# Gated cross-attention with a quantized feed-forward layer: scores 14 fills ahead, the turn behind P times V, and weights in halves

**Trace summary.** How to read it: one execution, slowest core, us unless ns; L and a number is a source line. 1 busy time by engine, 2 the same in 40 slices (tenths; PEclk the granted TensorE clock), 3 DMA queues, 4 the chain that set the end, 5 groups by cost and what they waited for, 6 DMA issues and landing times.

```text
span 235.4 us, 4642 instructions
## 1 busy us (share of the span) xinstructions
PE 213.7 (91%) x1760; PEld 127.5 (54%) x1760; DVE 168.9 (72%) x327; ACT 125.5 (53%) x241; POOL 129.7 (55%) x148
## 2 busy tenths in 40 slices
PE   0959999997997999999999999999969998999981
PEld 0435555663554555555655655344746664676661
DVE  4887858999799759759785862623774768664864
ACT  2015755953655358557655955346834752754430
POOL 5942514499399089954278300218644698648440
PEclk9967999997999799999999999799999999999997
DMA  6899001101022013014032121121222002002022
GB/s 178 265 362 322 15 0 47 42 15 37 16 73 97 3 54 122 13 52 125 28 99 71 45 76 67 52 92 58 65 90 69 1 0 91 3 0 89 4 89 89
DMA packets 19783, 17.75 MB, mean 75 GB/s; under 512 B 4016, under 2 KB 19248, under 8 KB 19760
## 3 DMA queue, kind: packets, MB, share of 16 engines
q1 hardware_dynamic: 19760, 17.44, 23.4%
HBM read 11.02 MB, written 6.42 MB: 74 GB/s over the span
## 4 chain that ended last, share of the span: by engine, by line
PE 69%; DVE 16%; POOL 5%; issue 5%; ACT 2%; DMA 1%; POOLq 1%; SPq 0%; DVEq 0%; ACTq 0%
PE ps L656 20%; PE ps L699 14%; PE ps L722 12%; PE ps L669 10%; DVE neg_max L498 7%; PE ps L765 5%; PE ps L672 4%; DVE nm_parts L510 2%; POOL f_lo L386 2%; PE ps L683 2%; PE ps L686 2%; DVE stats L536 1%; POOL x_sb L342 1%; POOL u_n L339 1%; DVE fu L609 1%
## 5 line engine op out<-in xcount | busy, mean ns | idle before, releaser
L420 ACT ACTIVATE p_t<-ps 128x512 f32<-128x512 f32 x128 | 70.5, 598 | 55.1 <-PE ps L672 55.1
L656 PE MATMUL ps<-km,qn 32*128 32x512 f32 x256 | 91.1, 671 | 8.8 <-POOL qn L307 5.8
L498 DVE TENSOR_REDUCE neg_max<-ps 128x2 f32<-128x512 f32 x128 | 80.9, 684 | 24.3 <-PE ps L656 24.0
L669 PE MATMUL ps<-qm,c_sb 32*128 32x512 f32 x256 | 92.1, 657 | 0.5 <-ACT p_t L420 0.5
L656 PEld LDWEIGHTS ps<-km,qn 32*128 32x128 f32 x256 | 35.2, 199 | 25.9 <-DVE neg_max L498 12.4
L722 PE MATMUL ps<-w_exp,w_gu 128*128 128x512 f16 x192 | 46.5, 387 | 2.9 <-DVE w_exp L547 1.8
L672 PE MATMUL ps<-max_t,sel 4*128 4x256 bf16 x256 | 43.0, 270 | 0.0
L386 POOL TENSOR_TENSOR f_lo<-fu,f_hi 128x512 fp32r<-128x512 f32 x23 | 29.3, 1276 | 24.1 <-ACT f_hi L438 24.1
L300 POOL TENSOR_SCALAR km<-c_sb,mask 128x256 f32<-128x256 f32 x32 | 15.9, 508 | 44.3 <-PE ps L656 42.8
L669 PEld LDWEIGHTS ps<-qm,c_sb 32*128 32x128 f32 x256 | 34.1, 189 | 2.7 <-issue 1.8
L672 PEld LDWEIGHTS ps<-max_t,sel 4*128 4x128 bf16 x256 | 20.7, 95 | 25.9 <-issue 20.8
(11 more groups left out here) (65 smaller groups left out, 199.5 us busy)
## 6 DMA issues: line engine op xcount, KB each, us to landing
u_scr<-u_sb SPq DMA_DIRECT2D x32, 128.0 KB
u_n<-u_scr SPq DMA_DIRECT2D x16, 128.0 KB
r_n<-r_scr SPq DMA_DIRECT2D x16, 128.0 KB
out_x<-p_t SPq DMA_DIRECT2D x16, 128.0 KB, 1.8
x_sb<-in_x SPq DMA_DIRECT2D x3, 512.0 KB, 7.7
c_sb<-in_ctx SPq DMA_DIRECT2D x3, 512.0 KB, 8.6
w_all<-in_L_ffn_gate_w SPq DMA_DIRECT2D x1, 768.0 KB, 9.1
w_all<-in_L_ffn_up_w SPq DMA_DIRECT2D x1, 768.0 KB, 9.5
```

The costliest lines, as they stand in the source:

```text
L420: nc.scalar.activation(p_t[:, b % 2, i, :], ps[:, PS_ST + n % BANKS, :], ACT.Exp, scale=DH ** -0.5).then_inc(exp_ok, 1)
L498: nc.vector.tensor_reduce(neg_max[:, b % 2, at:at + PAR], ps[:, s_bank(n), :].rearrange("p (e l) -> p e l", e=PAR), axis=AX.X, op=ALU.max, ...
L656: nc.tensor.matmul(ps[:, s_bank(n), :], qn[rows, b % 2, P * t:P * (t + 1)], km[rows, b % 2].rearrange("p e l -> p (e l)"), start=True, sto ...
L669: nc.tensor.matmul(ps[:, bank, :], c_sb[rows, b, P * t:P * (t + 1)], qm[rows, b % 4].rearrange("p e l -> p (e l)"), start=True, stop=False)
```

**Starting point.**

- time of the profiled execution: 237.19 us
- its span: 235.4 us
- TensorE busy (matmul): 213.7 us, 91%
- VectorE busy: 168.9 us, 72%
- ScalarE busy: 125.5 us, 53%
- GpSimd busy: 129.7 us, 55%
- granted TensorE clock, 14 to 25 us: 0.69
- the same, 55 to 65 and 75 to 85 us: 0.83 each
- chain that ended last, by engine: TensorE 69%, VectorE 16%, GpSimd 5%, issue 5%

**Reference program.**

```python
# x, ctx: (16, 128, 256); 8 heads of 16 rows each
def xattn(q, k, v, gamma):
    qk = einsum('bhdq,bhdl->bhql', qh, kh) / sqrt(16)
    sm = softmax(qk, axis=-1)                       # over 256 columns
    return gamma * einsum('bhql,bhdl->bhdq', sm, vh).reshape(16, 128, 256)

def quantized_matmul(x, w, scale):
    return (x @ w.astype(float8_e4m3fn).astype(x.dtype)) * scale

x = x + tanh(g_xattn) * xattn(layernorm(x), ctx, ctx, gamma)
h = layernorm(x)
fuse = silu(quantized_matmul(h, gate_w, gate_scale)) * quantized_matmul(h, up_w, up_scale)  # 256 -> 768
x = x + tanh(g_ffn) * quantized_matmul(fuse, down_w, down_scale)                            # 768 -> 256
```

**Patch.** The scores run 14 fills ahead instead of 12, and the row group of a transposed score follows from that distance (`ASIDE`), so that scores and transposed scores issued side by side still lie two groups apart. In the sixth fill's place TensorE does P times V first and the turn second, and ScalarE saves P times V there too, ahead of the two copies of the turn, instead of at the batch's end. VectorE's split of the maxima comes behind the first reduction of the next batch, and its other work between batches behind the second. The weights are rounded in six halves, one in each of six batches, instead of three wholes. The first batch's scores are issued as far as fill 10, then the turn, then fills 11 to 13.

```diff
-LEAD = 12
+LEAD = 14
+ASIDE = (LEAD + 2) % 4
+HALF = HT * I // 2
 # GpSimd
-            def rounded(m):
-                raw, exp = w_all[:, m], w_exp[:, m]
-                to = wd[:].rearrange("p t n -> p (t n)") if m == WD else w_gu[:, m]
-                pool.wait_ge(w_exp_ok, m + 1)
+            def rounded(k):
+                m, part = k // 2, slice(HALF * (k % 2), HALF * (k % 2 + 1))
+                raw, exp = w_all[:, m, part], w_exp[:, m, part]
+                to = wd[:].rearrange("p t n -> p (t n)")[:, part] if m == WD else w_gu[:, m, part]
+                pool.wait_ge(w_exp_ok, k + 1)
                 nc.gpsimd.tensor_tensor(raw, raw, exp, ALU.add).then_inc(w_sum, 1)
...
-                if b in (4, 6, 8):
-                    rounded((b - 4) // 2)
+                if 2 <= b < 8:
+                    rounded(b - 2)
 # ScalarE
                     exps(b, i)
+                    if i == 5 and b > 0:
+                        u_save(b - 1)
                     if i == 5 and b + 1 < NB:
                         max_out(b + 1)
                         v_out(b + 1)
...
-                if b > 0:
-                    u_save(b - 1)
 # VectorE
-            def binades(m):
-                raw, exp = w_all[:, m], w_exp[:, m]
+            def binades(k):
+                m, part = k // 2, slice(HALF * (k % 2), HALF * (k % 2 + 1))
+                raw, exp = w_all[:, m, part], w_exp[:, m, part]
...
-            for b in range(NB):
-                for i in range(FILLS):
-                    reduce_max(b, i)
-                split_max(b)
+            def between(b):
                 if b == 0:
...
                 if b in (0, 3, 7):
                     stats_group({0: 2, 3: 3, 7: 4}[b])
-                if b in (4, 5, 6):
-                    binades(b - 4)
+                if 1 <= b < 7:
+                    binades(b - 1)
...
+            for b in range(NB):
+                for i in range(FILLS):
+                    reduce_max(b, i)
+                    if i == 0 and b > 1:
+                        split_max(b - 1)
+                    if i == 1 and b > 0:
+                        between(b - 1)
+                if b in (0, NB - 1):
+                    split_max(b)
+            between(NB - 1)
 # TensorE
-                t, g = i // NG, (i + 2) % NG          # scores_t
+                t, g = i // NG, (i + ASIDE) % NG
...
-                            i = NG * t + (g + 2) % NG  # weighted
+                            i = NG * t + (g - ASIDE) % NG
...
-            for n in range(LEAD - 1):
+            for n in range(LEAD - 3):
                 scores(n)
             turn(0)
             pe.wait_ge(sel_ok, 4)
-            scores(LEAD - 1)
+            for n in range(LEAD - 3, LEAD):
+                scores(n)
...
                     if i == 4:
+                        if b > 0:
+                            weighted(b - 1)
                         if b + 1 < NB:
                             turn(b + 1)
-                        if b > 0:
-                            weighted(b - 1)
...
-                        pe.wait_ge(w_ok, 3)
+                        pe.wait_ge(w_ok, 6)
```

More of the change, by code:

```diff
@@ L325, in _ @@
             nc.gpsimd.memset(v_t[:].rearrange("p s t h c -> p (s t h) c")[:, :, 0:1], 1.0).then_inc(consts, 1)
-            def rounded(m):
-                raw, exp = w_all[:, m], w_exp[:, m]
-                to = wd[:].rearrange("p t n -> p (t n)") if m == WD else w_gu[:, m]
-                pool.wait_ge(w_exp_ok, m + 1)
+            def rounded(k):
[3 more added lines that the diff above has]
+                pool.wait_ge(w_exp_ok, k + 1)
                 nc.gpsimd.tensor_tensor(raw, raw, exp, ALU.add).then_inc(w_sum, 1)
-                pool.wait_ge(w_sum, m + 1)
+                pool.wait_ge(w_sum, k + 1)
                 nc.gpsimd.tensor_tensor(to, raw, exp, ALU.subtract).then_inc(w_ok, 1)
@@ L518, in binades @@
                                         ALU.bitwise_and).then_inc(w_and, 1)
-                v.wait_ge(w_and, m + 1)
+                v.wait_ge(w_and, k + 1)
                 nc.vector.tensor_scalar(exp, exp, E4M3_MIN_EXP, E4M3_MAGIC,
```

**Estimate beforehand.** TensorE was taken to set the pace while scores and their transposed copies run together, with VectorE's lateness costing 6.9 us. The sum was 234.4 - 6 (stalls recovered) + 1.2 (later start) = 229.6 us, range 227.0 to 233.0.

**After the run.** Slower: a run takes 1.4% more time than it did.

The changed kernel took 238.92 us in the median of 11 runs (237.07 to 241.29), against 235.79 us of the kernel before in the same series: ratio 1.0142, 95% interval 1.0087 to 1.0198. A second series gave 238.81 us and a ratio of 1.0128 (1.0069 to 1.0188). By these ratios the change made the kernel slower by about 3 us; 229.6 us was forecast. The ratios count fast runs alone, which leaves out 26 of the 38 runs that the kernel before had in the two later series; over all its 48 runs on record its median is 238.23 us, so that the size of the loss, 0.3% to 1.4%, depends on how its spread is counted.

The account below looks back on a forecast made before the run.

Parts of the forecast that it names:

- VectorE's lateness made the five long batches of the kernel before: Between 46.21 and 93.79 us: five batches take 47.58 us instead of 40.65 because VectorE is late, 6.9 us lost.
- VectorE has 1.2 us of weight work per batch, and six of the 6.9 us come back: VectorE, six batches: halved weight items of about 1.2 us make 6.9 us of work in 8.13; some 6 us saved.
- a batch with both keeps a stall: VectorE: the batch that has both statistics and a weight half still stalls; no separate size given.
- GpSimd's halves leave it, the split, free sooner: Split of the maxima, 2.04 us beside GpSimd's long passes: asked for 1.86 us later, with GpSimd's halves freeing it sooner.
- The start costs 1 to 1.5 us, and the tail returns little: First transposed score stands behind two more scores, each awaiting a 0.60 us reduction: costs 1 to 1.5 us; tail returns little.
- Nothing in an undisturbed batch changes: Unstated assumption: P-times-V blocks of undisturbed batches start 8.13 us apart, and the sum has no term for a change.
- The sum starts from 234.4 us: Whole kernel: the time before the change, taken as the first term of the sum, 234.4 us.
- The strongest way to the other side: VectorE's lateness moves behind the new place, long batches stay, the start loses 2 us: 236.4 us; no separate chance given.

**Why the prediction was wrong.**

**The change carries two costs of much the same size, and together they are larger than what it gives.** One is the distance of 14 fills: with it alone put back to 12 the kernel took 235.94 us instead of 238.81, 2.9 less. The other is that VectorE's half passes over the weights now run beside GpSimd's: with GpSimd's alone moved five batches later it took 235.19 us, 3.6 less. With both undone it took 232.45 us, 6.4 less, and each of its four runs lies under the lowest of 48 runs of the kernel before (234.04). So the rest of the change is a gain; the forecast had 1.2 us for the first cost and nothing for the second.

The cost of the distance has two parts. First, the start: the first transposed score came at 18.09 to 18.88 us in five traces with 14, and at 16.02 to 16.71 in three with 12. In TensorE's order of time (start, us, what):

```profile
18.59 1.19 PE L681 MATMUL ps<-qm,c_sb 32*128 32x512 f32 x1
```

This is it in the changed kernel; the same matmul with the distance of 12 alone put back:

```profile
16.02 1.21 PE L681 MATMUL ps<-qm,c_sb 32*128 32x512 f32 x1
```

Second, a batch without stalls takes 8.21 us from one P-times-V block to the next instead of 8.13, 1 us in twelve batches. With turn and P times V back in their old order the batch stayed at 8.20, so it isn't that order; what in the longer distance makes it was not found.

Point by point; the excess is the time from the first to the thirteenth P-times-V block beyond twelve batches without stalls, 6.9 us before and 5.3 after:

- *VectorE's lateness made the five long batches of the kernel before.* Right in kind: TensorE waited there 1.65 and 1.66 us for the split of the maxima. Left out was what follows such a wait. The P-times-V blocks behind these two took 2.89 and 3.43 us instead of 1.86, with a granted clock of 0.83 in 55 to 65 and in 75 to 85 us. In the changed kernel TensorE waited 1.20 us ahead of 44.99 us, and its scores matmuls then took 1.06 to 1.22 us instead of 0.59 to 0.69 until about 48 us.
- *VectorE has 1.2 us of weight work per batch, and six of the 6.9 us come back.* This step failed on size. The profile shows 1.6 us back. I took a half pass as half of a whole one that had run with GpSimd idle. Spread over six batches, VectorE's halves can meet GpSimd's passes over the half before: 2.05 or 2.06 us instead of 0.56 in four of the six. With four tiles' statistics VectorE's work between two reductions grew to 4.7 us (39.65 to 44.34), and TensorE ran out of banks; that a batch with both keeps a stall was forecast, its size was not. With GpSimd's passes five batches later every such pass took 0.56 us, the excess fell to 2.9 us and the time to 235.19 us. Even with both costs undone it is 2.8 us, so that 4.1 us came back and not six: nearly all of it is one batch (71.05 to 81.78 us) in which VectorE has statistics, reciprocals and a row of 128 x 64 that took 1.36 us beside a GpSimd pass instead of 0.25.
- *GpSimd's halves leave it, the split, free sooner.* True for the split: it took 2.03 and 2.04 us beside GpSimd's passes before, and at most 0.42 us in the batches of the changed kernel. But the half passes now stood where the split had been, and four of them waited instead of two splits. I had the split's row, named GpSimd's pass beside it, and did not ask what the moved passes would meet.
- *The start costs 1 to 1.5 us, and the tail returns little.* Right in kind, too small: the first P-times-V block came 1.85 us later, and with the distance put back 2.06 us earlier. I had counted the reductions at full pace. TensorE is at half speed in just this stretch (scores matmuls of 1.06 to 1.22 us), so that VectorE waits there for scores matmuls.
- *Nothing in an undisturbed batch changes.* I left this unsaid in the sum; it cost the other 1 us.
- *The sum starts from 234.4 us.* That was the median of two runs. With eight more it was 235.79 us, so the sum's first term was too low by 1.4 us whatever the change did.
- *The strongest way to the other side* named lateness behind the new place and 2 us at the start, which is near what happened, and its 236.4 us is nearer than the forecast. A change within 2% had a chance of 0.45, so the outcome was not ruled out; the range up to 233.0 left out both.

With the traces' terms the sum at the thirteenth P-times-V block is -1.6 + 1.85 + 0.95 = +1.2 us. Behind that block the two traces draw level, because the kernel before ran its first feed-forward block and the next four transposed scores at half speed in its profiled execution (2.94 and 1.59 us, against 1.83 and 1.06 after, 1.6 us in all). The medians of the first series say about +3 us: the profiled execution of the kernel before (237.19 us) lies 1.4 us above its median, and that of the changed kernel (237.20 us) 1.7 us below its own. Why executions of one kernel differ by that much stays open; single traces differ in where TensorE is slow.

**What to carry to other kernels.**

Running ahead further isn't free: each fill of distance stands in front of the first consumer, here in the stretch in which TensorE was slowest, and it moves the point in VectorE's order that the next block waits for. When work is cut in pieces and spread, ask which pieces will now run side by side with another engine's: cost a piece by a row in which that neighbour is busy. Here moving GpSimd's halves to later batches gave 3.6 us back, although one meeting with VectorE stayed. And count a stall of TensorE by the next block's start, and not by the wait alone: behind such waits the matmuls themselves took nearly twice as long here.

**What the runs showed of the hardware.**

VectorE's pass over 128 x 768 floats in SBUF took 0.56 us alone and 2.05 to 2.07 us beside a GpSimd pass; the 16-element split went from 0.2 to 0.4 us up to 2.04. It waits, rather than going slower in proportion: in the changed kernel the four long passes each ended 0.41 or 0.42 us after the GpSimd pass that was running, and one that began 0.28 us ahead of GpSimd's, at 51.69, took 0.72. The Trainium skill, page "SBUF — State Buffer", section "SBUF: two separate sides", says that GpSimd shares a port pair with VectorE's instructions in certain modes or with two inputs in SBUF, and that whichever starts first holds it for a whole instruction while the other blocks; the numbers here agree.

The granted clock of a stretch can be missing from a trace. The changed kernel's profile gives 1.00 for the start (PEclk is the third column from the end):

```profile
14.00:25.00 11.00, 11.00 (x46) 6.26 (x45) 8.55 (x25) 3.10 (x7) 4.00 (x8) 1.00 0.92 302
```

Yet scores matmuls there take 1.06 to 1.22 us, and 0.59 to 0.69 later. In the trace with both costs undone the same stretch has 0.59, with matmuls just as long. So a clock of 1.00 is to be checked against the length of a known matmul. The Trainium skill, page "TensorE: Matmul & The Clock Gate", section "Seeing it yourself", warns that these events are not always reliable; this case agrees.
